# Three stages in one program per engine, a separate order for the attention stage's last steps, and transfers in pairs

**Profiler page.** The page is one execution under the profiler, slowest core; times in us unless marked ns, Lnnn a source line. Parts: engine busy times, 40 slices in busy tenths (PEclk is TensorE's granted clock), DMA queues, the critical chain, the costliest instruction groups (busy, mean ns, idle before and its releaser), DMA issues. The chain is left out here.

```text
span 1174.9 us, 29557 instructions
## 1 busy us (share of the span) xinstructions
PE 1084.2 (92%) x9881; PEld 837.2 (71%) x9881; DVE 849.6 (72%) x2235; ACT 727.7 (62%) x1513; POOL 617.8 (53%) x612
## 2 busy tenths in 40 slices
PE   5999999999859999999999999349999999999992
PEld 4677666666636777666676666339989998899992
DVE  5999999999636777777777777435676767777753
ACT  4665666666447767777667766136676666667662
POOL 4888888788555666666666664300124223222323
PEclk8999999999979999999999999669999999999997
DMA  4222222223211122211112114131233223332200
GB/s 118 74 73 72 72 73 72 72 72 98 40 20 28 45 49 55 52 43 51 50 49 53 42 40 149 42 98 48 70 95 90 80 72 93 95 79 72 73 15 16
DMA packets 72195, 76.43 MB, mean 65 GB/s; under 512 B 30030, under 2 KB 59343, under 8 KB 72006
## 3 DMA queue, kind: packets, MB, share of 16 engines
q1 hardware_dynamic: 44800, 55.90, 16.2%
q0 software_dynamic: 26896, 19.11, 7.0%
q10 hardware_dynamic: 432, 0.57, 0.2%
HBM read 42.29 MB, written 35.80 MB: 66 GB/s over the span
## 5 line engine op out<-in xcount | busy, mean ns | idle before, releaser
L1506 POOL DMA_INDIRECT out<-res,token x64 | 98.3, 1536 | 307.1 <-DVE res L1679 292.5
L838 ACT ACTIVATE sq<-p_sel 128x1000 f32<-128x1000 f32 x200 | 201.9, 1011 | 71.0 <-PE p_sel L959 70.6
L391 POOL TENSOR_TENSOR feat<-qk_ext 125x544 f32<-125x544 f32 x150 | 179.0, 1223 | 27.5 <-ACT qk_ext L420 27.2
L1624 DVE TENSOR_TENSOR h_lo<-h,h_hi 128x492 fp32r<-128x492 f32 x128 | 84.8, 666 | 98.2 <-ACT h_hi L1532 97.7
L1603 PE MATMUL p_o<-w_hi,h_hi 128*123 128x256 f32 x512 | 146.2, 286 | 1.2 <-DVE h_lo L1624 1.2
L1603 PE MATMUL p_o<-w_hi,h_lo 128*123 128x256 f32 x512 | 143.8, 281 | 0.0
L1603 PE MATMUL p_o<-w_lo,h_hi 128*123 128x256 f32 x512 | 143.7, 281 | 0.0
L1528 ACT ACTIVATE h<-p_h,b_now 128x492 f32<-128x492 f32 x128 | 85.1, 665 | 75.1 <-PE p_h L1580 67.3
L576 DVE TENSOR_TENSOR feat<-p_k,qk_ext 125x2176 f32<-125x2176 f32 x50 | 121.2, 2424 | 10.3 <-ACT qk_ext L420 6.1
L975 PE MATMUL p_y<-sq,coef 128*32 128x250 f32 x1600 | 106.4, 384 | 2.4 <-ACT sq L838 2.1
L552 PE MATMUL p_acc<-feat,v 125*32 125x512 f32 x800 | 105.1, 599 | 2.0 <-POOL kv L398 2.0
(11 more groups left out here) (228 smaller groups left out, 2777.4 us busy)
## 6 DMA issues: line engine op xcount, KB each, us to landing
q_all<-in_w SPq DMA_DIRECT2D x16, 1024.0 KB, 9.7
slots<-blank SPq DMA_DIRECT2D x48, 167.2 KB
slot_rows<-slots SPq DMA_DIRECT2D x16, 501.6 KB
table<-t_st SPq DMA_DIRECT2D x50, 127.0 KB
x_all<-in_x SPq DMA_DIRECT2D x50, 125.0 KB
out<-row SPq DMA_DIRECT2D x25, 250.0 KB
out<-res,token POOLq DMA_INDIRECT x64, 5.2
q_all<-in_b SPq DMA_DIRECT2D x1, 984.0 KB
```

Of the source, the lines that this page charges most:

```text
L391: pool.tensor_tensor(products(u, h, h + 1), held_k(u, h, h + 1), shifted_k(u, h, h + 1), ALU.mult).then_inc(s_kkp, 1)
L838: act.activation(sq[:, g, r:r + 2, 2 * h:2 * h + 2, :].rearrange("p r c n -> p r (c n)"), bank[:].rearrange("p (r n) -> p r n", r=2)[:, :, ...
L1506: pool.indirect_dma_start(out, bass.IndirectOffsetOnAxis(ap=token[:, (2 * p + b - 2) % 4, i:i + 1], axis=0), res[:, b, i, :], None, bounds ...
L1624: dve.tensor_tensor(h_lo[:, c % 4, :], h32[:, c % 4, :], h_hi[:, c % 4, :].bitcast(F32), ALU.subtract).then_inc(s_hlo, 1)
```

**Starting point.**

| stretch of the span, us | PE busy | PE clock granted (1 is full) | ACT busy | DVE busy | POOL busy |
|---|---|---|---|---|---|
| 30 to 335, stage A and the way to B | 292.35 | 0.99 | 177.50 | 265.31 | 236.58 |
| 335 to 365, first steps of B | 24.75 | 0.87 | 19.94 | 14.76 | 19.74 |
| 365 to 735, stage B | 369.64 | 1.00 | 261.52 | 269.28 | 239.13 |
| 735 to 769, last steps of B | 10.90 | 0.61 | 3.14 | 13.09 | 11.54 |
| 769 to 784, start of C | 2.95 | 0.50 | 5.42 | 6.57 | 0.00 |
| 784 to 1150, stage C | 364.65 | 1.00 | 243.25 | 253.41 | 87.02 |

**Task.**

```python
xn = _layernorm(x)
x = x + gnn(xn, src, dst, weight, attn_l, attn_r) + mix(xn, Wqkv, bqkv, Wproj, bproj, temperature)
h = _layernorm(x)
logits = h @ gate_w + gate_b
probs = softmax(logits); idx = argmax(probs); prb = probs[idx]
pos = (cumsum(one_hot(idx)) * one_hot(idx)).sum(-1) - 1
buf[idx, pos] = h                       # rows with pos >= C = 977 are dropped
ybuf = relu(buf @ w1 + b1) @ w2 + b2    # 8 experts, 256 -> 1024 -> 256
x = x + nan_to_num(ybuf[idx, pos] * prb)
```

**Modification.**

- One block holds all three stages. Where the block boundary was, the queue of transfers waits for the scatters' semaphores ahead of the first slot rows.
- The last steps of stage B leave the pipeline's loop and get lists of their own on TensorE, ScalarE and VectorE, with other PSUM banks. The last pair's projection stands ahead of the transposes of its predecessor's rows.
- The first expert's weights are split ahead of its rows, from the time at which the last slot numbers are known. After the last scatter TensorE runs 18 matmuls whose result is not used.
- In stage A the input comes in pairs of tiles, the blank rows in 24 transfers instead of 48 (each twice as long, from a block that is read twice), and the alpha terms are stored in 25 transfers of two tiles along the way instead of one at the end. The selection matrix comes in three parts.
- ScalarE and VectorE prepare the second pair's queries ahead of the first attention step instead of in it.

In the diff, parts that are only indented anew or moved into functions are left out.

```diff
+        sync_e, gpsimd_e, scalar_e, tensor_e, vector_e = build_experts(nc, sem, ExitStack(), w1, w2, slots, out, ident, cst,
+                                                                       q_full, first)
+        with nc.Block() as block:
+            @block.sync
+            def _(sp):
+                sync_a(sp, bring)
+                sync_b(sp)
+                sync_e(sp)
+
+            @block.gpsimd
+            def _(pool):
+                gpsimd_a(pool)
+                gpsimd_b(pool)
+                gpsimd_e(pool)
+
+            @block.scalar
+            def _(act):
+                scalar_a(act)
+                scalar_b(act)
+                scalar_e(act)
+
+            @block.tensor
+            def _(pe):
+                tensor_a(pe, turn_first)
+                tensor_b(pe)
+                tensor_e(pe)
+
+            @block.vector
+            def _(dve):
+                vector_a(dve)
+                vector_b(dve)
+                vector_e(dve)
 
...
         b_two = sb("b_two", [128, 3 * D], F32R)
         eps_t = sb("eps_t", [PT, 1])
-        BI_A = 2
+        BI_A, AGAIN = 2, 2
         BLANK = E * SLOTS // FILLS_A
...
             def step(t, u, div):
-                if inside(t, FILLS_A):
-                    sp.dma_start(slots[bass.ds(t * BLANK, BLANK), :].rearrange("(p i) d -> p i d", i=BI_A),
-                                 blank[:]).then_inc(s_zero, 16)
-                if inside(t + 6, TILES):
-                    sp.wait_ge(s_x[u], (div(0, 2) + 3) * 16)
-                    sp.dma_start(x_all[:, t + 6, :], x_v[:, t + 6, :]).then_inc(s_x[u], 16)
-                if isinstance(t, int) and t == BRING:
+                if u == 0 and inside(t + 6, TILES):
+                    wait(sp, s_xp, div(0, 2) * 16)
+                    sp.dma_start(x_all[:, bass.ds(t + 6, 2), :], x_v[:, bass.ds(t + 6, 2), :]).then_inc(s_xp, 16)
+                if isinstance(t, int) and BRING <= t < BRING + 4:
                     sp.wait_ge(s_prep, 10)
                     sp.wait_ge(s_whi, 5)
-                    bring(sp)
+                    bring(sp, t - BRING)
                 if inside(t - 1, TILES):
                     sp.wait_ge(s_xt, t)
                     sp.dma_start(table_v[:, t - 1, :], t_st[:, 1 - u, :]).then_inc(s_tst[1 - u], 16)
+                if u == 0 and inside(t - 2, TILES):
+                    sp.wait_ge(s_alr, t)
+                    sp.dma_start(alr_v[:, bass.ds(t - 2, 2), :], alr[:, bass.ds(t - 2, 2), :]).then_inc(s_zero, 16)
+                if u == 1 and inside(t - 1, 2 * FILLS_A):
+                    sp.dma_start(slots[bass.ds(t * (BLANK // 2) - BLANK // 2, BLANK), :]
+                                 .rearrange("(p r i) d -> p r i d", r=AGAIN, i=BI_A),
+                                 blank[:].unsqueeze(1).to_broadcast([BLANK // (AGAIN * BI_A), AGAIN, BI_A, RW])
+                                 ).then_inc(s_zero, 16)
             run(sp, 0, TILES + 1, step)
-            sp.wait_ge(s_alr, TILES)
-            sp.dma_start(alr_v, alr[:]).then_inc(s_zero, 16)
-            sp.wait_ge(s_zero, 16 * (FILLS_A + 1))
+            sp.wait_ge(s_zero, 16 * (FILLS_A + TILES // 2))
...
@@ -447,8 +456,8 @@
                     act.wait_ge(s_ssm, t + 1)
                     wait(act, s_qn, t - 1)
                     act.activation(norm[:, u, :], ssm[:, u, :], ACT.Sqrt).then_inc(s_norm, 1)
-                if isinstance(t, int) and t == BRING + 2:
-                    act.wait_ge(b_src, 16)
+                if isinstance(t, int) and t == BRING + 4:
...
+                    if isinstance(t, int) and t < 2:
+                        dve.wait_ge(s_x[u], 16 * (div(0, 2) + 3))
+                    else:
+                        dve.wait_ge(s_xp, 16 * (div(4, 2) - 2))
...
             return 0 if inside(j - 2, PAIR_N) else 2, 4 if inside(j - 3, PAIR_N) else 2
 
-        def bring(sp):
-
-            sp.dma_start(sel_raw, pair_sel).then_inc(b_src, 16)
-            sp.dma_start(wproj[:], wprojT.rearrange("(g p) n -> p g n", p=128)).then_inc(b_ld, 16)
-            sp.dma_start(bproj_t[:], bproj.partition_broadcast(PT)).then_inc(b_ld, 16)
-            sp.dma_start(gate_t[:], gate_w.rearrange("(k p) n -> p k n", p=128)).then_inc(b_ld, 16)
-            sp.dma_start(gateb_t[:], gate_b.partition_broadcast(PT)).then_inc(b_ld, 16)
+        def bring(sp, n):
+
+            if n < 3:
+                part = slice(n * 512, (n + 1) * 512)
+                sp.dma_start(sel_raw[:, part], pair_sel[:, part]).then_inc(b_src, 16)
+            else:
+                sp.dma_start(wproj[:], wprojT.rearrange("(g p) n -> p g n", p=128)).then_inc(b_ld, 16)
+                sp.dma_start(bproj_t[:], bproj.partition_broadcast(PT)).then_inc(b_ld, 16)
...
 
             def step(j, r, div):
                 p = r % 2
@@ -868,8 +884,6 @@
                     turned(j, p, 1)
                     square(j, p, 2)
                     square(j, p, 3)
-                if isinstance(j, int) and j == 0:
-                    high(1, 1)
                 if inside(j - 3, PAIR_N):
...
@@ -917,9 +931,40 @@
             act.activation(coef[:, 1, :, :].rearrange("p c m -> p (c m)"), p_y[1][:, :], ACT.Copy,
                            scale=0.5).then_inc(s_acc, 1)
             act.wait_ge(s_two_s, 1)
-            act.wait_ge(s_zero, 16 * (FILLS_A + 1))
+            act.wait_ge(s_zero, 16 * (FILLS_A + TILES // 2))
             act.activation(s_two[:], p_dp[:, 0:D], ACT.Copy).then_inc(s_two_d, 1)
-            run(act, 0, PAIR_N + 3, step)
+            high(1, 1)
+            run(act, 0, PAIR_N, step)
+
+            def routed(m):
+
+                act.wait_ge(s_rd, m + 1)
+                wait(act, s_gt, m)
+                act.activation(rex[:], rd[:], ACT.Exp).then_inc(s_rex, 1)
+
+            def turned_x(m, bank):
+
+                act.wait_ge(s_trx, m + 1)
+                act.activation(x_T.rearrange("p k n -> p (k n)"), bank[:, 0:2 * NP], ACT.Copy).then_inc(s_evx, 1)
+
+            def logits(n, p, a, bank):
+
+                act.wait_ge(s_gate, n)
+                act.activation(lg[:, p, a:a + 2, :].rearrange("p t e -> p (t e)"), bank[0:PT, 0:2 * E],
+                               ACT.Copy).then_inc(s_gev, 1)
+
+            routed(PAIR_N - 3)
+            turned_x(PAIR_N - 2, p_tr)
+            wait(act, s_lgb, PAIR_N - 3)
+            logits(GEV_G23, 1, 0, p_tr)
+            logits(GEV_P22, 1, 2, p_sel[0])
+            turned_x(PAIR_N - 1, p_sel[1])
+            wait(act, s_lgb, PAIR_N - 2)
+            logits(GEV_G24, 0, 0, p_y[0])
+            routed(PAIR_N - 2)
+            logits(GEV_P23, 0, 2, p_dp)
+            routed(PAIR_N - 1)
+            logits(GEV_P24, 1, 2, p_y[1])
 
         def turn_first(pe):
...
 
-            run(pe, 0, PAIR_N + 3, step)
+            run(pe, 0, PAIR_N, step)
+
+            def turn_rows(m, bank):
+
+                pe.wait_ge(s_xst, 2 * (m + 1))
+                for q in range(2):
+                    for u in range(2):
+                        mm = pe.transpose(bank[:, q * NP + u * PT:q * NP + (u + 1) * PT],
+                                          x_st[:, m % 2, u, q * 128:(q + 1) * 128], ident[0:PT, 0:PT])
+                mm.then_inc(s_trx, 1)
+
+            def gate_rows(m, bank):
+
+                pe.wait_ge(s_evx, m + 1)
+                for u in range(2):
+                    for q in range(2):
+                        mm = pe.matmul(bank[0:PT, u * E:(u + 1) * E], x_T[:, q, u * PT:(u + 1) * PT], gate_t[:, q, :],
+                                       start=q == 0, stop=q == 1)
+                mm.then_inc(s_gate, 1)
+
+            def places(m, bank):
+
+                p = (m + 1) % 2
+                pe.wait_ge(s_oh, m + 1)
+                pe.matmul(bank[0:PT, 0:2 * E], tri_b[:], one_hot[:, p, :, :].rearrange("p u e -> p (u e)"),
+                          start=True, stop=False)
+                mm = pe.matmul(bank[0:PT, 0:2 * E], ones_b[:], before[:, p, :, :].rearrange("p u e -> p (u e)"),
+                               start=False, stop=True)
+                mm.then_inc(s_gate, 1)
+
+            contract(PAIR_N - 1, 3)
+            for u in range(2):
+                project(PAIR_N - 1, (PAIR_N - 1) % 2, u)
+            pe.wait_ge(s_evf, PAIR_N)
+            pe.wait_ge(s_gev, PAIR_N - 2)
+            turn_rows(PAIR_N - 2, p_tr)
+            pe.wait_ge(s_sqd, PAIR_N * FILLS)
+            turn_rows(PAIR_N - 1, p_sel[1])
+            gate_rows(PAIR_N - 2, p_tr)
+            places(PAIR_N - 3, p_sel[0])
+            gate_rows(PAIR_N - 1, p_y[0])
+            pe.wait_ge(s_x2, PAIR_N)
+            places(PAIR_N - 2, p_dp)
+            places(PAIR_N - 1, p_y[1])
 
...
                     dve.tensor_copy(rec_w[:], rec[:].unsqueeze(2).to_broadcast([PT, 2 * H, HD])).then_inc(s_rec, 1)
-                if isinstance(j, int) and j == 0:
-                    low(1, 1)
-                if inside(j - 4, PAIR_N):
...
@@ -1377,11 +1464,13 @@
             dve.wait_ge(s_fin, 6)
```

(209 more changed lines are left out.)

314 lines of the change are left out of this document (84 added, 230 removed).

**After the run.** The kernel now needs 0.74% more time.

The changed kernel took 1187.12 us (median of five runs, 1182.9 to 1189.28) where the kernel before, on the same chips, took 1177.76: a ratio of 1.0074, 95% interval 1.0046 to 1.0101. It is slower. The profiled execution took 1182.9 us, its span is 1181.1. It was the fastest of the five: the medians lie 9.4 us apart, the two profiled executions 6.0, and no trace shows where the others lost the rest.

The account below looks back on a forecast made before the run. The prediction took TensorE to bound all three stages and summed about 14 us at the seam from A to B and 10 us from B to C to 24 us, so 1153 us, 8 times in 10 between 1143 and 1162.

Parts of the forecast that it names:

- the sum of the prediction: Both seams together: about 14 us from A to B plus about 10 us from B to C, 24 us, so 1153 us.
- the alpha stores along the way: End of stage A: only a small last store remains; ScalarE's copy starts 9.43 us earlier, TensorE's first step about 7.6 us.
- Fewer, larger transfers in stage A: Stage A, input and blank rows: counted as nothing, with a few us of doubt either way.
- The statement that TensorE bounds all three stages: TensorE busy 369.64 of 370 us in mid stage B, 364.65 of 366 in stage C; the change leaves that work.
- The other side: Stage A: 25 tiny-packet alpha stores delay the staging copy 1.2 us each, about 1183 us; chance of slower 0.04.
- The seam from A to B: Stage A to B: first step about 7.6 us earlier, idle 3.01 us removed, most of 3.9 us clock loss back; about 14 us.
- The seam from B to C: Stage B to C: earlier last scatter, no meeting of engines, weights split early and warm clock; about 10 us together.
- the last scatter: End of stage B: with the new order, the last scatter is issued about 5 us earlier than 762.07.
- the read: Start of stage C: dropping the meeting of engines brings the first slot-row read about 3 us closer to the last scatter.
- 1 to 3 were to be won: Read to first expert matmul: weights split while rows travel and a warm clock take 1 to 3 us off 14.09 us.
- The range: Whole kernel: between 1143 and 1162 us, 8 times in 10, around 1153 us.

**Why the prediction was wrong.**

- **The main cause.** 25 stores of 250 packets of 16 bytes were put into stage A's stream of transfers, which had no room. With those stores alone put back to one at the end, stage A's last staging copy (ScalarE's copy of a tile's projections into a buffer, from which a store takes them to the table) starts at 313.9 us instead of 337.3 (312.27 before), and the kernel takes 1168.1 us instead of 1187.1. With the paired transfers alone undone it still takes 1183.5. Already before the change there were never fewer than two DMA packets in flight in the middle of stage A, which is read as two DMA engines full all through it, with no room for more packets; that it is two engines, and which, is inferred. With the stores the table stores land later, the staging copy waits up to 2.6 us for a buffer to come free, and TensorE, which did 2400 matmuls between 60 and 260 us, does 2144.
- **The step that failed** is the sum of the prediction, which has no term for the new transfers inside stage A. It booked the alpha stores along the way as a pure gain at the end of the stage, 9.43 us of ScalarE's wait and 7.6 us of TensorE's, and said of the other changes there "Fewer, larger transfers in stage A I count as nothing, with a few us of doubt either way". The alpha stores cost 23.4 us, about as much as the whole forecast of 24 us for the two seams, the stretches from one stage to the next; the paired transfers 1.6 to 4 us. The prediction gives no reason for the missing term. The mean DMA share of 0.22 before, over 16 engines, hides that the load lay on very few. Bandwidth in short slices (46 GB/s in 8 of 40 slices of 0.9 us) and the staging copy's waits of 19.1 us for the table stores were there to read before.
- **The statement that TensorE bounds all three stages**, given with numbers for stages B and C alone, was true of stage A only by a hair. With the blank rows cut for more DMA engines, and the 25 stores left in, a tile takes 5.73 us and TensorE is busy 199.73 of 200 us; before, a tile took 5.86 us ((312.27 - 25.1)/49). Transfers and TensorE were nearly in balance, so load added to the transfers shows in the time.
- **The other side was named correctly and given too small a chance.** The way to a slower kernel was described as the small alpha packets among the table stores, the staging copy waiting for these, 1.2 us for each of 25, about 1183 us. Measured are 23.4 us, 0.94 us for each, and 1187: the price per store was near, and a little high. It had a chance of 4%.
- **The seam from A to B was right**, in its waits and about in its size. Forecast about 14 us, measured 14.91 (from the last staging copy to the second step's first matmul, 42.20 us before and 27.29 after). ScalarE's copy no longer waits for a store, the idle time before the second pair's transposes is gone, and from the first step to the second the granted clock was 1.00 where it had been 0.76. In the four variants that keep the 25 stores the gain is 12.2 to 12.6 us; with the blank rows in 8 parts the clock fell again in the first step, to a mean of 0.81. With the one store back at the end, 5.6 us of the gain stay.
- **The seam from B to C gave half.** Forecast about 10 us, measured 4.95 from the last attention output to the first expert matmul (45.75 us to 40.80): the last scatter 3.6 us earlier (forecast 5), the read 2.7 us closer behind it (forecast 3), but then 1.36 us lost where 1 to 3 were to be won. The first slot rows took 10.73 us from read to use, where they took 8.95; the next expert's weights are now loaded right behind the read (at 774.99, where before they followed when the rows were in use), which may be the reason, but was not tried. And the 18 matmuls did not keep the clock: their work ended 5.36 us ahead of the transposes, and the first expert matmuls still took 0.61 us each, as before, against 0.38 at the full clock.
- **The range would have held without the transfers' cost, the sum not.** With the blank rows in 8 parts and everything else as changed, the kernel takes 1155.7 us, inside the range that was forecast (1143 to 1162) and 21 us less than before. But 5.8 us of that come from stage A, which is shorter than before (last staging copy at 306.4); the two seams give 17.3 us there, of the 24 that were forecast.

What stays open: of the 23.4 us, the alpha packets' own time on the engines, if five share it, is 25 x 50 x 8.9 ns = 11 us. The rest goes with other packets taking longer beside them (a blank packet 98.1 ns in the mean, 92.4 without the stores). Issued from ScalarE's queue the stores cost 10.4 us (last staging copy at 324.3 instead of 313.9), about their own time; so the other 13 us go with their place in the same queue as the others. There the issue of a table store took 2.73 us in the median, against 1.62 before the change and 0.48 with the stores on ScalarE's queue. Whether slow engines hold up the issue or the issue holds up the transfers was not separated.

**What to carry to other kernels.**

A mean DMA share says nothing about room: look at the bandwidth in short slices and at the number of packets in flight, from which the number of busy engines can be inferred; a stream that is never empty can set the pace even where TensorE looks busy 99% of the time. Moving a store off a seam into the loop pays only if its packets fit there; a packet of 16 bytes took as long as one of 32 (8.9 ns). When a change joins several parts, price the one that adds work to a stage's loop first, since it is paid once per iteration.

**What was not expected of the hardware.**

- 250 packets of 16 bytes, 4 KB in all, cost 0.94 us every pair of tiles (23.4 us in 25), about twice their own 0.45 us (50 packets of 8.9 ns, if each of five engines has a fifth).
- The same stores cost about half when issued from ScalarE's queue (last staging copy of stage A at 324.3 us instead of 337.3; 313.9 with one store at the end).
- Packets of 1044 bytes read over and over from a few partitions took 122.1 ns in the mean with the blank rows in 4 parts and 116.6 ns in 8 parts, longer than packets of 2088 bytes from 82 partitions (92.7 ns). With 4 parts the kernel before was 103 us slower (1280.3 us); with 8 parts the changed kernel was 31 us faster (1155.7 us).
